# The final layer norm of a graph layer: both centring matrices in one product, on two row tiles of TensorE

**Profiler page.** How to read it: one execution, slowest core, us unless ns; L and a number is a source line. 1 busy time by engine, 2 the same in 40 slices (tenths; PEclk the granted TensorE clock), 3 DMA queues, 4 the chain that set the end, 5 groups by cost and what they waited for, 6 DMA issues and landing times.

```text
span 408.9 us, 8279 instructions
## 1 busy us (share of the span) xinstructions
PE 382.4 (93%) x3740; PEld 153.1 (37%) x3740; DVE 285.1 (70%) x261; ACT 111.7 (27%) x135; POOL 105.3 (26%) x108
## 2 busy tenths in 40 slices
PE   0698996999999999999999999999999999999993
PEld 0434331343343334334333433433343343334463
DVE  4874999999837936983793698379269737926035
ACT  2322170710260071026007102500710250071031
POOL 1121580610160061016006102600610250072005
PEclk9999998999999999999999999999999999999998
DMA  6999979769939966992995699299579929400003
GB/s 192 389 386 386 381 259 340 277 222 375 387 100 367 387 224 229 393 387 78 371 386 218 235 393 387 78 372 387 211 238 392 386 85 369 178 3 2 2 2 128
DMA packets 57842, 108.16 MB, mean 264 GB/s; under 512 B 4048, under 2 KB 6608, under 8 KB 57808
## 3 DMA queue, kind: packets, MB, share of 16 engines
q1 hardware_dynamic: 55920, 107.55, 73.0%
q10 hardware_dynamic: 1888, 0.09, 0.3%
HBM read 106.32 MB, written 1.31 MB: 263 GB/s over the span
## 4 chain that ended last, share of the span: by engine, by line
PE 80%; issue 8%; POOL 4%; DMA 3%; DVE 3%; ACT 1%; POOLq 0%; SPq 0%
PE tT_ps L570 41%; PE h_ps L611 27%; PE h_ps L590 8%; PE tq_ps L580 2%; DMA rest<-in_adj_dram 2%; POOL rest_kept L304 2%; PE h_ps L556 1%; POOL x_sb L326 1%; DVE sets L436 1%; DMA x_sb<-in_x_dram 1%; DVE stats L434 1%; ACT sets L352 1%; ACT sets L341 0%; DVE stats L440 0%; POOLq L54 0%
## 5 line engine op out<-in xcount | busy, mean ns | idle before, releaser
L471 DVE STREAM_TRANSPOSE sets<-sets 128x2048 f32<-128x2048 f32 x80 | 176.6, 2274 | 0.2
L570 PE MATMUL tT_ps<-sets,e_sb 128*64 128x512 f32 x640 | 143.8, 601 | 0.0
L304 POOL COPY rest_kept<-rest 32x1024 f32<-32x1024 f32 x80 | 82.9, 1036 | 235.0 <-PE h_ps L590 230.7
L611 PE MATMUL h_ps<-sets,t_rep 32*64 32x512 f32 x2560 | 139.9, 589 | 0.6 <-ACT t_rep L376 0.6
L478 DVE STREAM_TRANSPOSE rest_kept<-rest_kept 128x2048 f32<-128x2048 f32 x20 | 45.0, 2288 | 69.0 <-POOL rest_kept L304 69.0
L361 ACT ACTIVATE rest_kept<-rest 32x1024 f32<-32x1024 f32 x80 | 84.3, 1054 | 27.1 <-PE h_ps L590 26.3
L611 PEld LDWEIGHTS h_ps<-sets,t_rep 32*64 32x64 f32 x2560 | 57.0, 132 | 82.1 <-issue 81.1
L570 PEld LDWEIGHTS tT_ps<-sets,e_sb 128*64 128x64 f32 x640 | 45.3, 138 | 86.8 <-issue 85.0
L368 ACT ACTIVATE tT_sb<-tT_ps 128x512 f32<-128x512 f32 x10 | 6.0, 598 | 155.9 <-PE tT_ps L570 155.9
L570 PE MATMUL tT_ps<-rest,e_sb 128*64 128x512 f32 x160 | 37.7, 612 | 3.5 <-DMA rest<-in_adj_dram 3.3
L590 PE MATMUL h_ps<-rest_kept,t_rep 128*64 128x512 f32 x160 | 36.1, 593 | 0.0
(11 more groups left out here) (49 smaller groups left out, 91.4 us busy)
## 6 DMA issues: line engine op xcount, KB each, us to landing
sets<-in_adj_dram SPq DMA_DIRECT2D x80, 1024.0 KB, 13.7
rest<-in_adj_dram SPq DMA_DIRECT2D x20, 1024.0 KB, 7.5
x_sb<-in_x_dram SPq DMA_DIRECT2D x5, 256.0 KB, 3.9
out_dram<-x_sb SPq DMA_DIRECT2D x10, 128.0 KB, 1.8
sets<-in_L_gnn_W_u_dram SPq DMA_DIRECT2D x2, 16.0 KB, 5.0
sets<-in_L_gnn_W_i_dram SPq DMA_DIRECT2D x2, 16.0 KB, 4.4
gamma_sb<-in_L_gnn_ln_gamma_dram ACTq DMA_DIRECT2D x1, 32.0 KB, 5.3
beta_sb<-in_L_gnn_ln_beta_dram ACTq DMA_DIRECT2D x1, 32.0 KB, 5.9
```

Of the source, the lines that this page charges most:

```text
L304: pool.tensor_copy(dst, src).then_inc(moved_pool, 1)
L471: nc.vector.transpose(tile, tile).then_inc(turned, 1)
L570: last = nc.tensor.matmul(tT_ps[p % 2][half * D:(half + 1) * D, :], e_sb[:, g * RB + r, :], nat_rows(p, g)[:, r, :], start=(g == 0 and r < ...
L611: nc.tensor.matmul(h_ps[a][j * D:(j + 1) * D, :], t_rep[part, s, b * D:(b + 1) * D], set_rows(p, j)[part, :, column:column + Q], start=(p ...
```

**Timings so far.**

- time, median of 3 runs: 410.58 us
- time of the profiled execution: 410.75 us
- its span: 408.9 us
- PE busy: 382.4 us, 93%
- DVE busy: 285.1 us, 70%
- ACT busy: 111.7 us, 27%
- POOL busy: 105.3 us, 26%
- mean granted TensorE clock: 0.993

**Reference program.**

```python
h = maximum(layernorm(x), 0)                     # per row of 64, eps 1e-5
u = par_u[0] * par_u[1] * (diag_u[:, None] * h[:2048] @ W_u) + h[:2048]
i = par_i[0] * par_i[1] * (diag_i[:, None] * h[2048:] @ W_i) + h[2048:]
e = concatenate([u, i])
g = adj @ (adj.T @ e)
mu, var = mean(g, -1), var(g, -1)
out = x + (g - mu) * rsqrt(var + 1e-5) * gamma + beta + h
```

**Modification.** The PSUM banks are declared in twos. The centring matrix and its product with gamma become one 64 x 128 operand, twice over the partitions. For each 128 rows of a pair, each of the two groups is multiplied by it on 64 of TensorE's rows, the two groups into two banks. The copies of h are cut into halves (pairs 0 and 1, pairs 2 and 3), and the last panel's `sum_rest` runs its first two blocks before the final products of pairs 0 and 1 and its other two behind them. The last pair's residual is added by VectorE, and that pair's second store is issued by ScalarE.

```diff
+        two_ps = [pb(f"two_ps{k}", [P, 2, BANK]) for k in range(4)]
+        h_ps = [two_ps[k // 2][:, k % 2, :] for k in range(PAIRS)]
+        tq_ps = two_ps[2][:, 1, :]
+        tT_ps = [two_ps[3][:, k, :] for k in range(2)]
...
-        c_blk = FREE[:, 15 * BANK:15 * BANK + P]
-        cg_blk = FREE[:, 15 * BANK + P:15 * BANK + 2 * P]
+        centring = FREE[:, 15 * BANK:15 * BANK + P].rearrange("p (m d) -> p m d", m=2)
...
+        def final_ps(k):
+            return two_ps[(3, 0, 1, 3, 0)[k]].rearrange("p j (r m d) -> p j r m d", m=2, d=D)
...
# SyncE: the stores
-                for g in BANKS[k]:
+                for g in BANKS[k][:1 if k == PAIRS - 1 else 2]:
...
# ScalarE
             act.wait_ge(main_summed, 1)
-            for a in range(2):
-                nc.scalar.activation(hT_main[:, :, a, :], h_ps[a][:, :].rearrange("d (s i) -> d s i", i=Q),
-                                     ACT.Copy).then_inc(hT_act, 1)
-            act.wait_ge(rest_summed, PANELS)
-            nc.scalar.activation(hT_last.rearrange("d (r q i) -> d r q i", q=NQ, r=RB),
-                                 h_ps[PAIRS - 1][:, :].rearrange("d (q r i) -> d r q i", q=NQ, r=RB),
-                                 ACT.Copy).then_inc(hT_rest, 1)
+            for half in range(2):
+                rows = slice(half * SET // 2, (half + 1) * SET // 2)
+                for a in range(2):
+                    nc.scalar.activation(hT_main[:, rows, a, :],
+                                         h_ps[a][:, :].rearrange("d (s i) -> d s i", i=Q)[:, rows, :],
+                                         ACT.Copy).then_inc(hT_act, 1)
...
             out_squares(0)
             for k in range(1, PAIRS):
+                if k == 2:
+                    act.wait_ge(rest_summed, PANELS)
+                    nc.scalar.activation(hT_last.rearrange("d (r q i) -> d r q i", q=NQ, r=RB),
+                                         h_ps[PAIRS - 1].rearrange("d (q r i) -> d r q i", q=NQ, r=RB),
+                                         ACT.Copy).then_inc(hT_rest, 1)
                 out_squares(k)
                 out_root(k - 1)
             out_root(PAIRS - 1)
+            act.wait_ge(out_ready, PAIRS)
+            dst, src = stores(BANKS[-1][1])
+            act.dma_start(dst, src).then_inc(stored, 16)
...
# VectorE (its copies of h are cut in the same way)
             out_scale(PAIRS - 1)
+            dve.wait_ge(out_scaled, PAIRS)
+            dve.wait_ge(res_ready, PAIRS)
+            dve.wait_ge(out_ready, PAIRS - 1)
+            rows = pair_rows(PAIRS - 1)
+            nc.vector.tensor_tensor(rows, rows, work((PAIRS - 1) % 2).rearrange("p (h r d) -> p h r d", h=2, d=D),
+                                    ALU.add).then_inc(out_ready, 1)
...
# TensorE
+            def finish_rows(k):
+                for r in range(RB):
+                    for j in range(2):
+                        part = slice(j * D, (j + 1) * D)
+                        if k == PAIRS - 1:
+                            rows = hT_last[part, r * P:(r + 1) * P]
+                        else:
+                            rows = hT_main[part, k * RB + r, :, :]
+                        last = nc.tensor.matmul(final_ps(k)[:, j, r, :, :], rows, centring[part, :, :],
+                                                start=True, stop=True)
+                        if r == RB - 1:
+                            last.then_inc(h_centred, 1)
...
             sum_main(LAST)
-            sum_rest(LAST)
+            sum_rest(LAST, range(SUB // 2))
+            pe.wait_ge(c_ready, 2)
             pe.wait_ge(hT_act, 2)
             pe.wait_ge(hT_dve, 2)
-            pe.wait_ge(c_ready, 2)
-            for k in range(PAIRS):
-                if k == PAIRS - 2:
-                    pe.wait_ge(hT_rest, 1)
-                if k == PAIRS - 1:
-                    pe.wait_ge(out_scaled, 1)
-                for matrix, bank in ((c_blk, centred_ps(k)), (cg_blk, scaled_ps(k))):
-                    for r in range(RB):
-                        if k == PAIRS - 1:
-                            rows = hT_last[:, r * P:(r + 1) * P]
-                        else:
-                            rows = hT_main[:, k * RB + r, :, :]
-                        last = nc.tensor.matmul(bank[:, r * P:(r + 1) * P], rows, matrix, start=True, stop=True)
-                    last.then_inc(h_turned, 1)
+            finish_rows(0)
+            pe.wait_ge(hT_act, 4)
+            pe.wait_ge(hT_dve, 4)
+            finish_rows(1)
+            sum_rest(LAST, range(SUB // 2, SUB))
+            finish_rows(2)
+            pe.wait_ge(out_scaled, 1)
+            finish_rows(3)
+            pe.wait_ge(hT_rest, 1)
+            pe.wait_ge(out_scaled, 2)
+            finish_rows(4)
```

More of the change, by code:

```diff
@@ L80, in gnn_layer_kernel @@
         stats = sb("stats", [P, PAIRS, 5, UB])
-        h_ps = [pb(f"h_ps{k}", [P, BANK]) for k in range(PAIRS)]
-        tT_ps = [pb(f"tT_ps{k}", [P, BANK]) for k in range(2)]
-        tq_ps = pb("tq_ps", [P, BANK])
+        two_ps = [pb(f"two_ps{k}", [P, 2, BANK]) for k in range(4)]
+        h_ps = [two_ps[k // 2][:, k % 2, :] for k in range(PAIRS)]
+        tq_ps = two_ps[2][:, 1, :]
+        tT_ps = [two_ps[3][:, k, :] for k in range(2)]
         x_in = [sem(f"x_in{u}") for u in range(PAIRS)]
@@ L123, in gnn_layer_kernel @@
         hT_rest = sem("hT_rest")
-        h_turned = sem("h_turned")
+        h_centred = sem("h_centred")
         out_squared = sem("out_squared")
@@ L204, in shifted, with final_rows, stores, pair_rows @@
             return (a + s) % NQ
[L207 to L213, removed]
+        def final_ps(k):
+            return two_ps[(3, 0, 1, 3, 0)[k]].rearrange("p j (r m d) -> p j r m d", m=2, d=D)
+        def final_rows(k, m):
+            return two_ps[(3, 0, 1, 3, 0)[k]].rearrange("p j (r m d) -> p (j r) m d", m=2, d=D)[:, :, m, :]
+        def stores(g):
+            return (out[g * ROWS:(g + 1) * ROWS, :].rearrange("(p r) d -> p (r d)", p=P),
+                    x_sb[:, g * RB:(g + 1) * RB, :].rearrange("p r d -> p (r d)"))
+        def pair_rows(k):
+            a, b = BANKS[k]
+            return x_sb[:, :, :].rearrange("p (g r) d -> p g r d", r=RB)[:, a:b + 1:b - a, :, :]
         block = ctx.enter_context(nc.Block())
@@ L264, in _ @@
                 sp.wait_ge(out_ready, k + 1)
-                for g in BANKS[k]:
-                    dst = out[g * ROWS:(g + 1) * ROWS, :].rearrange("(p r) d -> p (r d)", p=P)
-                    src = x_sb[:, g * RB:(g + 1) * RB, :].rearrange("p r d -> p (r d)")
+                for g in BANKS[k][:1 if k == PAIRS - 1 else 2]:
+                    dst, src = stores(g)
                     sp.dma_start(dst, src).then_inc(stored, 16)
@@ L308, in _ @@
             pool.wait_ge(t_turned, LAST)
-            pool.memset(c_blk, 0.0).then_inc(pstep, 1)
+            pool.memset(centring[:, 0, :], -1.0 / D).then_inc(pstep, 1)
             pool.wait_ge(pstep, 2)
[L311 to L314, removed]
+            pool.tensor_tensor(centring[:, 0, :], centring[:, 0, :], fold[:, :], ALU.add).then_inc(c_ready, 1)
             pool.wait_ge(c_ready, 1)
[L316 to L319, removed]
-            for k in range(PAIRS):
-                a, b = BANKS[k]
-                rows = x_sb[:, :, :].rearrange("p (g r) d -> p g r d", r=RB)[:, a:b + 1:b - a, :, :]
+            pool.tensor_tensor(centring[:, 1, :], centring[:, 0, :], gamma_sb[:, :], ALU.mult).then_inc(c_ready, 1)
+            for k in range(PAIRS - 1):
+                rows = pair_rows(k)
                 pool.wait_ge(out_scaled, k + 1)
                 pool.wait_ge(res_ready, PAIRS)
-                pool.tensor_tensor(rows, rows, work(k % 2).rearrange("p (r h d) -> p h r d", h=2, d=D),
+                pool.tensor_tensor(rows, rows, work(k % 2).rearrange("p (h r d) -> p h r d", h=2, d=D),
                                    ALU.add).then_inc(out_ready, 1)
@@ L396, in _ @@
             act.wait_ge(main_summed, 1)
-            for a in range(2):
-                nc.scalar.activation(hT_main[:, :, a, :], h_ps[a][:, :].rearrange("d (s i) -> d s i", i=Q),
-                                     ACT.Copy).then_inc(hT_act, 1)
-            act.wait_ge(rest_summed, PANELS)
-            nc.scalar.activation(hT_last.rearrange("d (r q i) -> d r q i", q=NQ, r=RB),
-                                 h_ps[PAIRS - 1][:, :].rearrange("d (q r i) -> d r q i", q=NQ, r=RB),
-                                 ACT.Copy).then_inc(hT_rest, 1)
+            for half in range(2):
[4 more added lines that the diff above has]
+                                         ACT.Copy).then_inc(hT_act, 1)
             def out_squares(k):
-                act.wait_ge(h_turned, 2 * k + 1)
+                act.wait_ge(h_centred, 2 * (k + 1))
                 if k >= 2:
                     act.wait_ge(out_summed, k - 1)
-                nc.scalar.activation(work(2 + k % 2), centred_ps(k)[:, :], ACT.Square).then_inc(out_squared, 1)
```

(21 more changed lines are left out.)

**Predicted.** It took TensorE as pacing before and VectorE as bounding after the third pair: last scaling 403.0, last add 404.2, stores 404.3, end 2.2 us later at 406.5 instead of 408.9. Forecast 408.3 us, 8 in 10 between 407.2 and 409.9.

**Effect.** Change in run time: -0.36%.

The changed kernel takes 409.22 us (median of 20 runs, 408.05 to 410.74), the kernel before 410.89 us in the runs beside it (median of 20): a ratio of 0.9964, 95% interval 0.9951 to 0.9976. By this ratio it is 1.5 us less, between 1.0 and 2.0 us.

What follows compares the result with a forecast made beforehand.

Steps and rivals of the forecast that it cites:

- the overlap of the row tiles: Final products: two 64-row tiles overlap, so 16 matmuls for one pair take about 1.1 us instead of 2.05.
- The way to slower that it named: Final products: weight loads also stand in line, 192 ns each, 3.1 us a pair, about 416 us; slower 0.05.
- The earlier start: Final products: behind half of each copy and half the sum, they start at about 391.6 us instead of 393.27.
- the other half of the sum: Middle of the final products: it takes about 1.8 us and holds up the third pair until 396.5 us.
- if the row tiles did not overlap: Final products: a pair's finishing stays near 2 us, the split sum eats the earlier start, about 410.1 us.
- The layer norm: Last panel, products to scalings: the last scaling comes at 403.0 us, against 404.6 before.
- 1.65 us of VectorE a pair: After the third pair: VectorE bounds, with sum, reciprocal and scaling needing about 1.65 us a pair.
- The last add: Last pair's residual: moved to VectorE behind GpSimd's fourth add, it ends near 404.2 us instead of 406.3.
- the tail: Last stores: on two queues both start near 404.3 us, the end follows 2.2 us later as before, 406.5.
- the 0.4 us between two issues: Last stores before the change: the last store starts at 406.7 us, 0.4 us behind its twin.

**Why the prediction was nearly right, and where it missed.**

The forecast was 408.3 us against 410.58, 2.3 us less, with a range of 407.2 to 409.9; measured are 409.22 against 410.89, 1.5 us less by the ratio of the runs (1.0 to 2.0). Direction and range held; the gain was too large by some 0.8 us. Where times are split up below, they are counted from the first matmul of the last rows' sum (TensorE's work for h of the last 1024 rows) to the end of the profiled span, 19.21 us before and 17.50 after. A scaling is VectorE's last pass over one of the five pairs of row groups.

**The main cause is that a pair's final products take TensorE little more than half the time that they took before.** Before, TensorE paced the layer norm: 16 instructions a pair, 115 ns apiece (80 in 9.20 us; the forecast's 2.05 us a pair was the first pair's). Two 64-row tiles with both matrices as one operand run them at 64 ns. With this part alone put into the kernel before, the stretch falls from 19.21 to 17.97 us and the ratio is 0.997 (0.995 to 0.999): 1.24 of the 1.71 us. Of that, 0.85 us come from the first two pairs, which the first scaling needs, and 0.43 from the faster steps behind it. With the whole change but the products on the whole array, the stretch is 19.35 us and the ratio 0.9999. The forecast had the overlap of the row tiles right (about 1.1 us a pair; measured 2.06 us for two). The way to slower that it named did not come: the weight loads, 188 ns each, overlap as well.

**The earlier start is worth nothing, also with the row tiles.** The forecast let the products start 1.7 us earlier (393.27 - 391.6), and from the sum's start they do by 1.54 us. It also saw that the other half of the sum would hold up the third pair, but let that cancel the earlier start only if the row tiles did not overlap. The two cancel even so: with the sum in one piece again, ahead of the first product, and all else as changed, the stretch is 17.55 us, 0.05 more. The first gap between scalings is then 1.43 us instead of 2.99. A sum of 3.65 us ahead of the pairs costs no more than half of it in their middle. On the whole array, where the forecast still left 0.5 us of gain (410.1 us), there is none: there the split sum makes the last scaling end 0.47 us later than before.

**The layer norm was sized 0.3 us too short.** From the sum's start to the end of the last scaling the forecast has 13.3 us (403.0 - 389.69), the trace 13.61 (404.01 - 390.40). Its third pair was to be centred 6.8 us behind the sum's start (396.5 - 389.69), though its own terms add up to 7.0 (391.6, three pairs of 1.1 and half a sum of 1.8 give 396.7); that pair's squares begin at 7.12 (397.52 - 390.40), behind a half sum of 1.94 us where 1.8 were counted. From there to the end of the last scaling the forecast has 6.5 us and the trace 6.49, and that is partly luck. It counted 1.65 us of VectorE a pair; where nothing holds VectorE, one scaling follows another by 1.43 us. It did not count that the last pair's products reuse the banks that the second scaling empties: they wait 1.48 us for it, and VectorE then waits 0.56 us for that pair's squares. So VectorE's passes set the pace only in part.

The last add, forecast 1.2 us behind the last scaling, ends 1.33 us behind it, still 0.39 better than GpSimd's: with the last add back on GpSimd the stretch is 17.89 us.

**The step that failed is the tail: "both start near 404.3 and the end follows 2.2 us later as before".** The two stores do start together, but the end follows 2.56 us behind the last add, as in the kernel before (2.58): the slower of two that start together lands after up to 2.1 us instead of 1.7 to 1.8. Two cases fix this. With the last add on GpSimd and the stores on two queues the tail is 2.56 us, so the queue earns next to nothing over before. With the last add on VectorE and both stores on SyncE it is 2.84 us: the last add is then only 0.82 us behind the fourth pair's instead of 1.24, its first store is issued right behind the fourth pair's, and that issue takes 0.45 us instead of 0.33. In the span the second queue recovers those 0.28 us, 0.20 if the spans are read to two decimals. But the device time goes on behind the span, for 2.02 us with the second queue and 1.80 without. In device time the second queue is therefore worth nothing that these runs can show: the ratios are 0.9964 with it and 0.9963 without.

The forecast took the 0.4 us between two issues for time on the path of the end. The Trainium skill, page "DMA: Bandwidth & Descriptors", section "Issuing engines are not separate DMA queues", says that DMAs started by ScalarE, SyncE or GpSimd run on the same 16 DMA engines and that starting them from several saves only the time of the issue; the trace agrees that no more is to be had, and here most of the 0.4 us of issue came back as landing time, 2.1 us against 1.8.

The three differences, 0.30 in the layer norm, 0.13 at the add and 0.26 in the tail, make up the 0.69 us between the forecast stretch (406.5 - 389.69 = 16.81) and the measured 17.50. The 0.22 us behind the span come on top; the forecast had no term for them, though with 2.3 us in time it stayed 0.1 below its own 2.4 us in the span. What takes them is open. Why two stores that start together land later is open too. That the fourth pair's stores come closer is not needed for it: with the last add on GpSimd they start 0.84 us ahead of the last ones, as before, and the slower of the last two still takes 2.1 us. Sharing the DMA engines fits: in that run the bytes of the last two stores move in one burst, before in two with a fall to 95 GB/s between them. No run shows it by itself.

**What to carry to other kernels.**

When the other engines wait for one engine's throughput at every step of a pipeline, cut that engine's work per step before you bring its start forward. Here an earlier start, with the postponed work in the middle, gave back all that it had gained, because a later step waited for that work. Judge a split by when the last outputs of the slowest stage come, not by when the first one comes. And count a tail of stores from the last result to the end of the device time: here a second issuing queue took 0.20 us off the span and added about 0.22 us behind it.

**What the runs showed of the hardware.**

- Of two stores of 128 KB that start in the same moment from two queues the slower lands after up to 2.1 us; where one starts 0.4 us behind the other on one queue, each lands after 1.7 to 1.8 us. The end of the span is the same within 0.1 us (2.56 and 2.58 us behind the last add).
- The device time exceeds the span by 2.01 to 2.03 us in the four kernels in which ScalarE issues the last store, and by 1.79 to 1.80 us in the three in which SyncE issues all of them.
- 128-column float32 products on two 64-row tiles ran at 64 ns an instruction (32 in 2.06 us), against 115 to 119 ns on the whole array, while the median duration of one stayed at 272 and 275 ns: two start within 36 ns every 112 ns, instead of one every 112 ns.
- The same work ahead of the change reached the last rows' sum at 388.52 to 391.21 us in the seven profiled executions. That spread of 2.7 us is larger than the whole gain, and only a stretch counted from an event inside the trace shows effects of 0.1 to 0.4 us.
